# First loads reordered, and identity products in TensorE's opening waits, in an eight-core macaron block

**Profile.** One profiled execution on the slowest core, in us unless ns is written; L12 is line 12 of the kernel. 1 busy time (PEld: TensorE's weight loads), 2 busy tenths in 40 slices (PEclk: granted clock), 3 DMA queues, 4 the chain that ended last, 5 costly groups with the idle time before them and its releaser, 6 DMA issues.

```text
span 287.8 us, 5746 instructions; the slowest of 8 cores (285.6 to 287.8 us)
## 1 busy us (share of the span) xinstructions
PE 262.3 (91%) x2232; PEld 196.5 (68%) x2232; DVE 166.8 (58%) x435; ACT 136.6 (47%) x292; POOL 35.0 (12%) x79
## 2 busy tenths in 40 slices
PE   6599999999999999999899959989879988999993
PEld 6488898789977788866788846644435545556782
DVE  1436987544775659886577862499996830000223
ACT  2357235963237733166521265533335458777521
POOL 4000300034000060001243000200020010000100
PEclk9689999999999999999999979999999999999998
DMA  6998011599902048400079204590000000000001
GB/s 74 314 279 248 0 43 32 128 192 220 164 2 74 0 112 146 73 2 2 3 189 184 36 0 112 139 182 13 2 1 2 2 2 2 2 2 3 0 0 36
DMA packets 15818, 21.73 MB, mean 76 GB/s; under 512 B 3056, under 2 KB 14064, under 8 KB 15408
## 3 DMA queue, kind: packets, MB, share of 16 engines
q1 hardware_dynamic: 15792, 21.38, 33.0%
HBM read 15.48 MB, written 3.80 MB: 67 GB/s over the span
## 4 chain that ended last, share of the span: by engine, by line
PE 75%; DVE 17%; DMA 3%; ACT 2%; issue 2%; SPq 0%; DVEq 0%; ACTq 0%
PE ps L1078 28%; PE ps L1152 22%; PE ps L1266 8%; DVE mxp L1017 6%; PE ps L1251 5%; DVE ps L912 4%; DMA raw_u<-in_up_w 3%; PE ps L1247 2%; PE ps L1210 2%; PE ps L1111 2%; PE ps L1070 2%; DVE xn L899 1%; PE ps L1222 1%; DVE Q L1029 1%; PE ps L1287 1%
## 5 line engine op out<-in xcount | busy, mean ns | idle before, releaser
L834 ACT ACTIVATE pr<-ps 128x512 f32<-128x512 f32 (+3 forms) x96 | 46.7, 493 | 35.1 <-PE ps L1251 33.2
L1152 PE MATMUL ps<-wd,hT 128*128 128x256 f32 x256 | 58.1, 380 | 0.0
L1078 PE MATMUL ps<-xT,wall 128*128 128x512 f32 x192 | 53.2, 424 | 0.6 <-DVE mxp L912 0.6
L1152 PEld LDWEIGHTS ps<-wd,hT 128*128 128x128 f32 x256 | 48.0, 190 | 6.2
L1078 PEld LDWEIGHTS ps<-xT,wall 128*128 128x128 f32 x192 | 37.0, 194 | 8.6 <-DVE mxp L912 0.9
L912 DVE CUSTOM_DVE_ANT_0 ps<-ps,mask 128x512 f32<-128x512 f32 (+1 forms) x48 | 41.3, 879 | 2.1 <-PE ps L1222 2.0
L1266 PE MATMUL ps<-pr,V 128*17 128x128 f32 (+6 forms) x768 | 34.4, 253 | 1.2 <-ACT sums L841 1.1
L1251 PE MATMUL ps<-Q,K 128*128 128x128 bf16 (+6 forms) x384 | 33.5, 209 | 1.2 <-DVE Q L1029 1.2
L1251 PEld LDWEIGHTS ps<-Q,K 128*128 128x128 bf16 x384 | 22.3, 100 | 9.5 <-issue 2.1
L795 ACT ACTIVATE sd<-mv,eps_z 128x1 f32<-128x1 f32 x18 | 5.3, 294 | 45.3 <-DVE mv L974 45.3
L765 ACT ACTIVATE relu<-ps 128x512 f32<-128x512 f32 x32 | 19.1, 597 | 13.7 <-PE ps L1078 13.4
(11 more groups left out here) (107 smaller groups left out, 318.7 us busy)
## 6 DMA issues: line engine op xcount, KB each, us to landing
k_parts_d<-parts SPq DMA_DIRECT2D x8, 384.0 KB, 3.7
K<-k_parts_d SPq DMA_DIRECT2D x4, 768.0 KB, 8.8
raw_x<-in_xT SPq DMA_DIRECT2D x8, 256.0 KB, 7.6
K<-ones SPq DMA_DIRECT2D x4, 512.0 KB, 6.5
K<-k_parts_d SPq DMA_DIRECT2D x4, 512.0 KB, 10.9
raw_u<-in_up_w SPq DMA_DIRECT2D x4, 256.0 KB, 8.0
wd<-in_down_w SPq DMA_DIRECT2D x1, 1024.0 KB, 10.5
x<-in_x SPq DMA_DIRECT2D x2, 512.0 KB, 7.0
```

The lines of the kernel that those rows point to most:

```text
L834: nc.scalar.activation(pr[:, e % NPR, :, q0:P], ps[:, bank_of(event), :].rearrange("p (j q) -> p j q", j=G)[:, :, q0:P], ACT.Exp, scale=SC ...
L1078: mm = nc.tensor.matmul(dst, lhs(a, k), rhs(b, k), start=(n == 0), stop=(n == 3 * len(chunks) - 1))
L1152: mm = nc.tensor.matmul(ps[:, bank_of(ring), 0:D], hid[:, i, P * j:P * j + P], wd[:, i, :], start=(i == 0), stop=(i == IC - 1))
```

**Starting point.**

| quantity | value |
|---|---|
| three runs | 293.06, 290.19 and 319.59 us; median 293.06 |
| the profiled execution's own time | 289.56 us |
| its span on the slowest core | 287.8 us (all cores 285.6 to 287.8) |
| TensorE busy | 262.3 us, 91% |
| VectorE, ScalarE, GpSimd busy | 58%, 47%, 12% |
| mean granted clock of TensorE, the eight cores | 0.979 to 0.986 |
| TensorE busy in the first two slices of 7.2 us | 6 and 5 tenths |
| granted clock in the first three slices | 9, 6 and 8 tenths |
| chain that ended last | TensorE 75%, VectorE 17%, DMA 3% |

**Computes.**

```python
x = x + 0.5 * ffn(layernorm(x))
x = x + attn(layernorm(x))          # 16 heads of 16, causal
x = x + 0.5 * ffn(layernorm(x))

def ffn(h):
    logits = h @ gate_w                      # 256 x 8
    routing, _ = top_k(logits, 2)
    hid = square(relu(h @ up_w))             # 256 x 1024
    y = hid @ down_w + (h @ expert_w) * routing.sum(-1)
    return layernorm(y) * gamma + beta
```

**Patch.** Two of the four up quarters are now issued ahead of the turned rows. The mean product of the second quarter comes before the splitting of the turned rows in the list of events, and so does its conversion on VectorE and ScalarE. The identity products become 18 at the start and 9 in each of two later places, and they are plain matmuls in place of transposes.

```diff
+WARM = 18
...
-    add(("warm",))
+    add(("warm", WARM))
     add(("center", 0))
+    add(("warm", WARM // 2))
+    add(("center", 1))
     add(("xsplit", 0, 0))
     add(("xsplit", 0, 1))
-    add(("center", 1))
+    add(("warm", WARM // 2))
     for c in range(NC):
...
-            load_up(0)
+            for n in range(QU // 2):
+                load_up(n)
             for k in range(KC):
                 load_turned(0, k)
-            for n in range(1, QU):
+            for n in range(QU // 2, QU):
                 load_up(n)
...
-                    for _ in range(16):
-                        nc.tensor.transpose(ps[:, 7, 0:P], ident[:], ident[:])
+                    for _ in range(what[0]):
+                        nc.tensor.matmul(ps[:, 7, 0:P], ident[:], ident[:], start=True, stop=True)
```

**After the run.** Change in run time: +0.61%.

The changed kernel took 294.36 us (median of 18 runs, 292.4 to 295.63), the kernel before 293.14 us over 18 runs beside it. The ratio is 1.0061, with a 95% interval of [1.0037, 1.0084]: about 1.8 us slower, between 1.1 and 2.5. That is within 2% and yet a real loss; the forecast was no change, in a range that ended at 294.3. The ratios leave out disturbed runs, above all those in which the four cores of one die ran longer at a lower clock; the medians do not.

The account below looks back on a forecast made before the run. TensorE bounds the kernel, busy 91% of the span; the opening's savings are given back by later conversion of the turned rows, between 1 us gained and 1 us lost: likeliest 291.6 us, range 289.3 to 294.3.

Parts of the forecast that it names:

- The wait for the second quarter goes, and the clock stays up: Opening: TensorE's 3.58 us wait and probably the low clock go; first up product saves 1.5 us, mean products about 1.
- Identity products at 0.23 us each: Opening: at 0.23 us each, two more delay the first mean product to 5.6; nine more run until 9.1.
- The chain of conversion behind it: Behind the second mean product: subtraction 0.69, cast 0.65, turned-row casts 1.29, subtraction 0.69 us; ends at 13.5, TensorE waits 1.3.
- A load in second place lands at 8.57: Load queue: second place landed at 8.57 us, fourth at 10.11, so the second mean product finds its data at 9.1.
- What the low clock costs: Opening before: clock falls to 0.81 in the wait; six matmuls of the first up product take 3.12 us, otherwise 1.62.
- Slower by a second fall of the clock: Wait before first up product grows, clock falls, half speed some 6 us: 3 us lost, 294.5; chance beyond 2% slower 0.02.

**Why the prediction missed.**

**The main cause.** The change made the kernel slower by 0.61% [0.37, 0.84], about 1.8 us, because it puts plain identity products, each at twice the cost of a transpose, and the conversion of the second quarter's weights ahead of the first up product, and these delay it by more than the full clock gives back. That product starts at 15.26 us instead of 11.03, mean of the eight cores. The full clock returns only about 1.6 us of these 4.2, so that by the second group of twelve up matmuls, the mark used here for the end of the opening, a core is 2.7 us behind (21.07 against 18.41). Two parts of the change were undone singly, and each alone brings the time back to about that of the kernel before: with the identity products written as transposes the ratio was 0.9987 [0.9953, 1.0022]; with the turned rows split ahead of the second quarter's conversion it was 1.0000 [0.9964, 1.0036], an interval that only just misses that of the change.

**The loss lies in the opening.** In the profiled executions the mean span of the eight cores rose from 286.9 to 289.7 us, by 2.8, and what lies behind the mark took 268.4 us before and 268.6 after, mean of the cores. Over all executions that the ratios keep, the mean span is 287.4 us for the kernel before and 290.1 for the change, the same 2.7 us. That leaves next to nothing, in the mean of the cores, for the rest of the kernel. The time of the kernel is that of its slowest core, and shows 1.8 us, in an interval of 1.1 to 2.5.

**How the parts add up.** By the start of the second group of twelve, mean of eight cores in one execution of each kernel, filling the old wait with transposes gains 1.8 us (18.41 to 16.57); the new load order on top loses 2.0 (18.54); the new order of conversion, with the filling split as the change has it, loses 1.2 (19.71); writing the products as plain matmuls loses 1.4 (21.07). The differences between cores are as large as one such step, so each is rough. The mean spans, over 9 to 29 executions, size them otherwise: the filling gains 1.3 us, the load order loses about 0.6, the order of conversion 1.2, and the plain products 2.3. Either way the steps add up to 2.7 or 2.8 us; by the steadier measure the plain products are the largest loss. Each value holds for the step taken in this sequence; the load order was not undone alone in the changed kernel.

**The wait for the second quarter goes, and the clock stays up: right.** On core 3, the one the forecast was read from, the mean product of the second quarter waited 3.58 us for its load before and not at all after, and the granted clock stayed 1.00 until past 20 us. A wait of 1.4 us ahead of the first up product did not lower it, and that product took 1.65 us instead of 3.12, as forecast.

**Identity products at 0.23 us each: the step that failed.** The forecast took the duration of the old warm-up, 16 transposes in 3.68 us, for plain products. The diff changes the form as well as the number: each plain product is recorded as two matmuls, and each of these takes as long as a transpose. From start to start that was 0.213 us at first and 0.11 later, in both forms. So the eighteen plain products at the start took 6.49 us on core 3 (5.66 to 7.13 on the eight cores), 0.36 each, where 4.1 was allowed. The first mean product began at 7.98 us where 5.6 was forecast, and the second at 10.86 where 9.1 was. The nine products between the two took 2.17 us where 2.1 was allowed, and that is luck: twice the work, at twice the speed of the rows that the price came from. The Trainium skill, "FP8 and Floating Point Precision", section "TensorE Precision Notes", says that a true FP32 product makes four passes through the array. The trace shows two records for each plain product, and twice a transpose's time; how many passes either form makes, no run here shows.

**The chain of conversion behind it: right, and merely shifted.** From the second mean product to the first up product the forecast had 4.4 us (9.1 to 13.5); it took 4.43 (10.86 to 15.29), with a wait of TensorE of 1.4 us where 1.3 was forecast. The whole miss at the first up product of that core, 1.8 us (15.29 against 13.5), is the mis-sized filling. It is what made a second up product forecast for 16.1 us begin at 17.45, against 15.88 before: a loss of 1.6 us on this core in place of 0.2.

**A load in second place lands at 8.57: too late.** The forecast took this from the wait of ScalarE for the turned rows, which stood second in the old queue. With an up quarter in second place and nothing put between them, both mean products ran back to back from 5.12 to 7.92 us. It did not change the sum, since the filling hid it.

**What the low clock costs: read from an unusual core.** The forecast set its 16.1 us for the second up product against the 15.88 of the slowest core, the one that the page shows. Another core of the kernel before, core 4:

```profile
10.45 2.56 PE L1078 MATMUL ps<-xT,wall 128*128 128x512 f32 x6 [1.61 <-DVE xT L930]
...
14.15 3.18 PE L1078 MATMUL ps<-xT,wall 128*128 128x512 f32 x12
```

On six of the eight cores the second up product began at 14.15 to 14.61 us. There was less to win than core 3's rows promised, and at the second group of twelve those cores lost 2.0 to 3.7 us, more than the 1.45 of core 3. This is the second step that failed, and of nearly the same size: the forecast lost 0.2 us at the second up product (16.1 against 15.88), while in the mean of the cores it began at 17.42 us instead of 14.74. Of the 2.5 us that the forecast lacks, 1.3 are the later start in the new kernel and 1.1 the earlier one in the old.

**Slower by a second fall of the clock: not what happened.** The forecast's strongest way to a slower end was a longer wait ahead of the up product and a clock that falls again. In the changed kernel the clock did not fall in the opening on any core. It did fall with the identity products as transposes, where on core 4 TensorE waited 2.55 us and the product took 2.90 us.

**What stays open.** The mean span rises by 2.7 us and the time of the slowest core by 1.8, with an interval of 1.1 to 2.5; whether that difference is more than noise is not shown. It is also open what decides which core ends last. On core 3, the spans differ by 4.5 us (287.8 to 292.3) and the opening by 1.45. The rest of it lies behind 160 us, where the granted clock of a core falls once, twice or not at all. Windows on core 3, first before, then after (after the stretch and its length stand the busy times of PE, PEld, DVE, ACT and POOL, then PEclk, DMA share and GB/s):

```profile
215.00:220.00 5.00, 4.52 (x60) 2.39 (x59) 4.12 (x9) 2.88 (x6) 0.53 (x3) 1.00 0.02 5
```
```profile
215.00:220.00 5.00, 4.97 (x52) 2.59 (x52) 3.41 (x6) 2.16 (x5) 0.99 (x5) 0.50 0.02 5
```

This second late fall is on two of eight cores of the changed kernel's execution and on none of the one before; but a core had it, too, with the transposes, with the rows first, and with the filling alone, the last of which is faster. So it can't be put down to the change by these runs. In the mean of the cores it adds nothing: behind the mark two cores of the changed kernel had no such fall and were faster (266.7 and 267.0 us), and those with two were slower (270.8 and 271.2), around the mean of 268.6.

**What to carry to other kernels.**

Filling TensorE's waits pays only as far as the filling ends before the awaited data lands: price it from rows of the very same instruction at the same speed, for a plain f32 identity product here cost twice a transpose. When a load or a conversion is pulled forward, ask what it is put ahead of: here the first up product needed the turned rows and not the second quarter's weights, and converting these weights first cost about 1.8 us. And read an opening on all cores before pricing it, since the slowest one is not the usual one. Where a change is worth 1 or 2 us, the mean span over all cores and runs tells more than the opening of one execution.

**What the runs showed of the hardware.**

Twice the cost for the same shape: behind the first mean product nine plain f32 identity products took 2.17 us and nine transposes 1.15 (0.24 against 0.13 each). The plain product is recorded as two matmuls, 0.11 us from start to start, and the transpose as one, 0.11 as well.

The clock column did not show the slow start. Windows of the changed kernel, core 3, all with identity products back to back (a window counts the records that it cuts as well):

```profile
3.60:4.60 1.00, 1.00 (x7) 1.00 (x7) 0.00 (x0) 0.00 (x0) 0.69 (x2) 1.00 0.17 6
...
6.60:7.90 1.30, 1.30 (x14) 1.30 (x14) 0.00 (x0) 0.00 (x0) 0.00 (x0) 1.00 0.98 140
```

Seven matmuls in 1.00 us became fourteen in 1.30, with PEclk 1.00 in both. From start to start of single records it was 0.213 us until 6.1 us and 0.112 from 6.4 on. On the eight cores of this execution the step came between 4.6 and 7.6 us, and with it the end of the eighteen products. The Trainium skill, "TensorE: Matmul & The Clock Gate", Part 1, says that the array starts throttled and that activity releases it; the durations agree (0.213 us, then 0.112), the recorded clock of the first microseconds, 1.00, does not. So the first warm-up's duration can't be carried to a later filling: sixteen transposes took 3.64 us at the start and fourteen 1.69 behind the first mean product.

Transposes alone brought the speed up: with the identity products as transposes, on core 4, they ran 0.213 us apart until 4.5 us and 0.11 from there on, and the mean product at 5.10 us ran four matmuls in 1.03 us, full speed, with nothing but 18 transposes before it. The same page of the Trainium skill, Part 4, says that transpose mode does not count as busy for the clock; for these f32 transposes the measurement decides otherwise.

The same first load landed at different times: the first mean product waited for it until 5.6 and 6.6 us on two cores of the kernel before, and until 6.1 to 6.7 us on four cores of the run with the transposes in the old wait and two up quarters loaded first; on their other cores it began at 4.9 to 5.5.
